# Context product taken for even tokens only, in a fused attention and gated recurrence kernel

### What is the reference?

```python
x = x + softmax((x + bias) @ f.T) @ f
ctx = causal_ema(x, tau_ctx)                    # h = alpha * h + x, token by token
wg = sigmoid(concat([x, ctx], -1) @ Wg.T + bg)
gated = x * wg
h1 = gelu(x @ Wn1.T + bn1)                      # exact gelu, 64 channels
mod = 0.5 + sigmoid(h1 @ Wn2.T + bn2)           # 32 modulations
traces = [causal_ema(gated * mod[..., d], tau_raws[d]) for d in range(32)]
temporal = einsum("dbtc,dc->btc", traces, softmax(blend, axis=0))
gate = sigmoid(temporal @ Wtemp.T + btemp)
soma = gelu(x @ Wsoma.T + bsoma)
out = (soma * gate) @ Wout.T
x = x + layernorm(out) * gamma + beta
```

### Which lines change?

The context itself is made: after x2 is turned into attP and its low part taken, VectorE scans attP in place, so that attP holds ctx. Of it only the even tokens are kept, rounded and low (ctxh, ctxl), and TensorE makes Wc ctx for them (`context_product`, 256 columns) in attP's second bank. ScalarE puts this product into tailP twice: as it is for the even tokens, and times alpha for the odd ones, since ctx[2i+1] = alpha ctx[2i] + x[2i+1]. TensorE then accumulates onto it Wx x for the even tokens and (Wx + Wc) x for the odd ones (`gate_sums`, Wa is the sum of the halves). For this x2h, x2l and everything made from them (soma's product, hidden layer) hold even and odd tokens apart, and are put back in order where they leave PSUM. The scan in tailP falls away. The order of calls changes on every engine; of these orders the diff below shows ScalarE's and TensorE's steady ones. VectorE's calls `context(k)` and `context_low(k)` after `x2_low`, ahead of `hidden_sum`.

```diff
@@ -88,6 +88,7 @@
         Wn1 = packed(2 * CT * D, CT, P)
         Ws = packed(PARTS[1], CT, D)
         Wo = packed(PARTS[2], CT, D)
+        Wa = packed(WC, CT, D)
...
@@ -134,10 +135,8 @@
         rowinv = sb("rowinv", [P, NB, ST])
         x2b = sb("x2b", [P, 2, NB, ST, D])
         x2T = sb("x2T", [P, CT, NB, S])
-        PAD = 2
-        x2hP, x2lP = sb("x2h", [P, CT, NB, PAD + S], F32R), sb("x2l", [P, CT, NB, PAD + S], F32R)
-        x2h, x2l = x2hP[:, :, :, PAD:], x2lP[:, :, :, PAD:]
-        before_h, before_l = x2hP[:, :, :, PAD - 1:PAD - 1 + S], x2lP[:, :, :, PAD - 1:PAD - 1 + S]
+        x2h, x2l = sb("x2h", [P, CT, 2, NB, S // 2], F32R), sb("x2l", [P, CT, 2, NB, S // 2], F32R)
+        ctxh, ctxl = (sb(n, [P, CT, NB, S // 2], F32R) for n in ("ctxh", "ctxl"))
...
@@ -169,6 +168,7 @@
         w4 = once[:, WC + S + 3 * P:WC + S + 3 * P + CT * P].rearrange("p (t r n) -> p t r n", r=REP, n=NT)
         blT = once[:, WC + S + 3 * P + CT * P:WC + S + 3 * P + CT * P + CT * NT].rearrange("p (t n) -> p t n", n=NT)
 
+        both_x = once[:, WC + S + 4 * P + CT * P:WC + S + 4 * P + CT * P + CT * D]
...
@@ -235,6 +237,14 @@
                 eng.wait_ge(s, value)
 
         HALVES = (1, 2, 3)
+
+        def by_parity(v):
+
+            return v.rearrange("p (b i q) -> p q b i", b=NB, q=2)
+
+        def parity(v):
+
+            return v.rearrange("p (q b i) -> p q b i", b=NB, q=2)
...
@@ -537,10 +545,11 @@
             def weights_high(i):
 
                 act.wait_ge(w_in[i], 16)
-                if i == 0:
-                    act.wait_ge(c_wg, 2)
                 if i == 2:
                     act.wait_ge(c_wo, CT)
+                if i == 0:
+                    act.wait_ge(c_wg, 1)
+                    act.copy(WH[:, WC:], both_x)
                 act.copy(WH[:, PARTS[i]:PARTS[i + 1]], raw[i]).then_inc(w_high[i], 1)
 
...
@@ -579,7 +588,7 @@
                     if not r:
                         return
                     need(act, soma_ps, s * 2 + t + 1)
-                    act.activation(soma[:, pr, t, :], tailP[:, t, :], ACT.Gelu,
+                    act.activation(by_parity(soma[:, pr, t, :]), parity(tailP[:, t, :]), ACT.Gelu,
                                    bias=bsC[:, t:t + 1]).then_inc(soma_sb, 1)
 
...
@@ -628,7 +637,7 @@
                     if r and not z:
                         act.wait_ge(soma_ps, 2)
                         act.wait_ge(g_dv, 2)
-                    act.copy(x2h[:, t], attP[:, t, :].rearrange("p (b s) -> p b s", s=S))
+                    act.copy(x2h[:, t], by_parity(attP[:, t, :]))
 
                 def x2_whole(t):
...
+                def context_high(k):
+
+                    if not a:
+                        return
+                    need(act, scan_dv, (s + 1) * 4 + (k + 1) * NB)
+                    need(act, cx_ps, (s + 1) * 2)
+                    act.copy(ctxh[:, k], attP[:, k, :].rearrange("p (b i q) -> p b i q", b=NB, q=2)[:, :, :, 0])\
+                       .then_inc(ctxh_sb, 1)
+
+                def context_put(e):
+
+                    if not a:
+                        return
+                    need(act, cx_ps, (s + 2) * 2)
+                    if not r:
+                        act.wait_ge(c_biasrow, 1)
+                    if z:
+                        need(act, y_dv, (s - 1) * 4 + 2 * e + 2)
+                    elif r:
+                        need(act, soma_sb, s * 2 + e + 1)
+                    c = attP[:, 1, e * S:(e + 1) * S]
+                    act.copy(tailP[:, e, 0:S], c)
+                    act.activation(tailP[:, e, S:], c, ACT.Copy, scale=alphaX[:, 0:1]).then_inc(put_sb, 1)
...
@@ -744,101 +777,115 @@
                         return
                     if not r:
                         act.wait_ge(c_halved, 3)
-                    need(act, scan_dv, (s + 1) * 4 + (t + 1) * NB)
+                    need(act, g_ps, (s + 1) * 2 + t + 1)
                     act.activation(tailP[:, t, :], tailP[:, t, :], ACT.Tanh, bias=bgC[:, t:t + 1],
                                    scale=0.5).then_inc(thG_act, 1)
...
             def steady(t):
 
+                t.sum_high(0)
+                t.sum_high(1)
                 t.exps(0)
-                t.sum_high(0)
                 t.exps(1)
-                t.sum_high(1)
                 t.soma_gelu(0)
-                t.soma_gelu(1)
                 t.prob_high(0)
                 t.prob_high(1)
+                t.soma_gelu(1)
                 t.temporal_tanh(0)
                 t.keep_gated(0)
                 t.temporal_tanh(1)
                 t.gated_high(0)
+                t.gated_high(1)
                 t.keep_gated(1)
-                t.next_keys_high()
-                t.gated_high(1)
                 t.x2_high(0)
                 t.x2_whole(0)
+                t.squares(0)
                 t.x2_high(1)
                 t.x2_whole(1)
-                t.squares(0)
+                t.context_high(0)
                 t.squares(1)
+                t.context_high(1)
                 t.variance()
                 t.hidden_shift()
                 t.hidden_gelu()
                 t.hidden_high()
+                t.context_put(0)
                 t.mods_tanh()
+                t.context_put(1)
                 t.keep_mods()
                 t.gate_tanh(0)
+                t.gate_tanh(1)
                 t.keep_turned_mods()
-                t.gate_tanh(1)
+                t.next_keys_high()
 
             with act.Fori(0, (PAIRS - 4) // 2) as i:
...
@@ -1098,6 +1147,7 @@
                     need(pe, x2l_dv, (s + 2) * 2)
                     if not r:
                         pe.wait_ge(c_wn1, 1)
...
@@ -1134,26 +1184,32 @@
                     pe.matmul(attP[:, 0, :], Wn2h[:, :], hs[:, :], start=True, stop=False)
                     pe.matmul(attP[:, 0, :], Wn2l[:, :], hs[:, :], start=False, stop=True).then_inc(m_ps, 1)
 
-                def gate_sums(e):
+                def context_product(e):
 
                     if not a:
                         return
                     if not r:
                         pe.wait_ge(w_low[0], 1)
-                        pe.wait_ge(c_biasrow, 1)
-                        pe.wait_ge(c_pad, 2)
-                    if not z:
-                        need(pe, x2T_sb, (s + 2) * 2)
-                        need(pe, x2l_dv, (s + 2) * 2)
-                    if z:
-                        need(pe, y_dv, (s - 1) * 4 + 2 * e + 2)
-                    elif r:
-                        need(pe, soma_sb, s * 2 + e + 1)
+                    need(pe, ctxl_dv, (s + 2) * 2)
                     for k in range(CT):
-                        thrice(tailP[:, e, :], blocks(Wg, CT + k, e), both(x2h, x2l, k), k == 0, False)
-                    for k in range(CT):
-                        ins = thrice(tailP[:, e, :], blocks(Wg, k, e), both(before_h, before_l, k),
-                                     False, k == CT - 1)
+                        ins = thrice(attP[:, 1, e * S:(e + 1) * S], blocks(Wg, CT + k, e), (ctxh[:, k], ctxl[:, k]),
+                                     k == 0, k == CT - 1)
+                    ins.then_inc(cx_ps, 1)
+
+                def gate_sums(e):
+
+                    if not a:
+                        return
+                    if not r:
+                        pe.wait_ge(c_wlow, 1)
+                    need(pe, put_sb, (s + 1) * 2 + e + 1)
+                    for q, w in enumerate((Wg, Wa)):
+                        for k in range(CT):
+                            h, l = x2h[:, k, q], x2l[:, k, q]
+                            at = blocks(w, k, e)
+                            for v, x in zip((at[0], at[1], at[0]), (h, h, l)):
+                                ins = pe.matmul(tailP[:, e, q * S:(q + 1) * S], v, x, start=False,
+                                                stop=(k == CT - 1 and x is l), skip_group_check=True)
                     ins.then_inc(g_ps, 1)
 
...
@@ -1161,14 +1217,15 @@
                     if not a:
                         return
                     need(pe, thM_sb, s + 2)
+                    need(pe, put_sb, (s + 2) * 2)
                     transposes(attP[:, 1], lambda i: thM[:, i * P:(i + 1) * P], mN_ps)
...
@@ -1247,57 +1308,59 @@
 
             def steady(t):
 
+                t.soma_sums(0)
+                t.near_unit(0)
                 t.scores(0)
-                t.near_unit(0)
                 t.near_unit(1)
                 t.scores(1)
                 t.near_unit(2)
-                t.soma_sums(0)
                 t.near_unit(3)
                 t.soma_sums(1)
+                t.near_unit(4)
+                t.turn_gated(0)
+                t.near_unit(5)
                 t.turn_prob(0)
-                t.near_unit(4)
-                t.near_unit(5)
                 t.turn_prob(1)
-                t.turn_gated(0)
+                t.near_unit(6)
                 t.temporal(0)
-                t.near_unit(6)
                 t.near_unit(7)
+                t.near_unit(8)
                 t.temporal(1)
```

(171 more changed lines are left out.)

223 lines of the change are left out of this document (117 added, 106 removed).

### What did one profiled run look like?

How to read it: one execution, slowest core, us unless ns; L and a number is a source line. 1 busy time by engine, 2 the same in 40 slices (tenths; PEclk the granted TensorE clock), 3 DMA queues, 4 the chain that set the end, 5 groups by cost and what they waited for, 6 DMA issues and landing times.

```text
span 636.1 us, 12042 instructions
## 1 busy us (share of the span) xinstructions
PE 619.9 (97%) x3692; PEld 548.6 (86%) x3692; DVE 557.9 (88%) x1084; ACT 344.4 (54%) x738; POOL 456.7 (72%) x333
## 2 busy tenths in 40 slices
PE   8898899999999999999999999999999999999995
PEld 6686798898989989898898989889898988889894
DVE  6899689898989989898997989899898989989987
ACT  5862364656546464654647465464745646464324
POOL 2438768859497795949769594976959597695881
PEclk9999899999999999999999999999999999999999
DMA  8610040314123030401313041121313113100001
GB/s 275 224 48 0 1 150 34 116 54 129 33 73 108 33 115 33 148 33 66 104 44 115 33 144 37 60 92 63 115 33 121 60 41 108 67 1 2 33 1 68
DMA packets 14928, 48.02 MB, mean 75 GB/s; under 512 B 1938, under 2 KB 2104, under 8 KB 14904
## 3 DMA queue, kind: packets, MB, share of 16 engines
q1 hardware_dynamic: 14904, 47.73, 22.3%
HBM read 39.30 MB, written 8.42 MB: 75 GB/s over the span
## 4 chain that ended last, share of the span: by engine, by line
PE 87%; DVE 6%; DMA 3%; issue 1%; POOL 1%; ACT 1%; SPq 0%; POOLq 0%; DVEq 0%; ACTq 0%
PE nearP L949 13%; PE tailP L915 11%; PE tailP L917 11%; PE tailP L916 11%; PE recP L1062 8%; PE attP L974 8%; PE attP L926 5%; PE recP L1120 3%; PE attP L915 2%; PE attP L916 2%; PE attP L917 2%; PE recP L926 2%; PE recP L1119 2%; PE recP L1123 2%; PE recP L1121 2%
## 5 line engine op out<-in xcount | busy, mean ns | idle before, releaser
L372 POOL TENSOR_TENSOR acc<-acc,prod 128x960 f32<-128x960 f32 (+14 forms) x240 | 293.3, 1222 | 71.0 <-DVE prod L1529 58.0
L1529 DVE TENSOR_TENSOR prod<-nearP,gT 128x384 f32<-128x384 f32 (+10 forms) x351 | 173.3, 513 | 13.6 <-PE nearP L949 12.1
L949 PE MATMUL nearP<-ms,near 128*128 128x256 f32 (+4 forms) x512 | 149.3, 364 | 2.4 <-DVE prod L1529 2.4
L949 PEld LDWEIGHTS nearP<-ms,near 128*128 128x128 f32 x512 | 88.9, 191 | 15.7 <-issue 3.3
L915 PE MATMUL tailP<-x2h,WH 128*128 128x512 f32 x192 | 77.2, 402 | 0.0
L917 PE MATMUL tailP<-x2l,WH 128*128 128x512 f32 x192 | 76.0, 396 | 0.0
L916 PE MATMUL tailP<-x2h,WL 128*128 128x512 f32 x192 | 75.9, 395 | 0.0
L1062 PE MATMUL recP<-gn,lv 128*128 128x256 f32 x256 | 63.6, 379 | 0.1
L379 POOL TENSOR_TENSOR rstd<-varE,negHalf 128x4 f32<-128x4 f32 x15 | 15.3, 1018 | 67.2 <-ACT varE L691 67.2
L974 PE MATMUL attP<-kT,xT 128*128 128x256 f32 x240 | 59.3, 392 | 2.5 <-DVE WL L1488 2.1
L974 PEld LDWEIGHTS attP<-kT,xT 128*128 128x128 f32 x240 | 45.6, 195 | 9.8 <-issue 2.3
(11 more groups left out here) (200 smaller groups left out, 1581.7 us busy)
## 6 DMA issues: line engine op xcount, KB each, us to landing
xT<-in_x_chn SPq DMA_DIRECT2D x16, 512.0 KB, 3.4
kT<-in_f_chn SPq DMA_DIRECT2D x16, 512.0 KB, 5.3
kn<-in_f_pos SPq DMA_DIRECT2D x16, 512.0 KB, 3.3
xn<-in_x_pos SPq DMA_DIRECT2D x16, 512.0 KB, 3.4
out<-y SPq DMA_DIRECT2D x15, 512.0 KB, 2.7
bias<-bias_rows SPq DMA_DIRECT2D x15, 256.0 KB, 4.5
prod<-in_weights SPq DMA_DIRECT2D x1, 640.0 KB, 6.8
acc<-in_weights SPq DMA_DIRECT2D x1, 512.0 KB, 6.6
```

The source lines that it names most:

```text
L372: pool.tensor_tensor(d, d, src, ALU.add).then_inc(near_pool, 1)
L949: ins = pe.matmul(p[:, at:at + CHN * k], near[:, j, t * P:(t + 1) * P], ms[:, pr, :].rearrange("p (c k) -> p c k", k=CH)[:, :, 0:k], start ...
L1529: dve.tensor_tensor(dst, src, gv, ALU.mult).then_inc(near_dv, 1)
```

### How long did it take before?

| | |
|---|---|
| time, median of 3 runs | 641.39 us (641.2 to 642.74) |
| the profiled execution | 638.04 us, span 636.1 us, mean granted TensorE clock 0.994 |
| TensorE matmul busy | 619.9 us, 97%, 3692 matmuls |
| TensorE weight load busy | 548.6 us, 86% |
| VectorE busy | 557.9 us, 88% |
| ScalarE busy | 344.4 us, 54% |
| GpSimd busy | 456.7 us, 72% |
| chain that ended last | TensorE 87%, VectorE 6%, DMA 3%, the rest 1% each or less |

### What was predicted before the run?

The prediction took TensorE, busy for 37.40 of 37.4 us a pair, to set the time: 641.4 - 21.5 for its columns + 3 for waits and the first pairs = 623 us, range 615 to 638.

### Faster or slower?

New time over old: 0.9681, so faster.

The changed kernel takes 621.34 us (619.02 to 622.39) against 641.3 us: a ratio of 0.9681, 95% interval 0.9649 to 0.9713. Its profiled execution took 621.56 us, that of before 638.04 us, so the two traces differ by 16.5 us (16.3 us in the spans) where the medians differ by 20.0 us. The profiled execution is thus one of its fastest, and what the others did in the 2 to 3 us more, no trace shows.

A forecast was written before the change was run, and what follows sets the result against it.

The forecast's parts named there:

- TensorE's columns: Gate sums on TensorE: 24 x 0.233 = 5.6 us becomes 36 x 0.118 = 4.25 us, 21.5 us less over 16 pairs.
- given back: 2 to 4 us lost again to waits for a VectorE 94% busy and in the two first pairs.
- the first pairs: Two first pairs: added chain and extra weight rounding less well hidden, within the 2 to 4 us taken back.
- ScalarE's and VectorE's new work: Off TensorE, a pair: ScalarE's copies and puts add 2.3 us, VectorE's two subtractions 0.8 us; both still fit, VectorE barely.
- the longer chain through attP: From x2 to the turned modulation: exceeds 37.4 us, paces pairs at say 38 us, time 651 us; slower given 0.09.

### Why was the prediction right, and where it was off?

The forecast was 623 us (615 to 638) and the kernel took 621.34 us, against 641.3 us before. The mechanism was right; that the total came within 2 us is in part luck. By the traces TensorE's columns gave 23.8 us, where 21.5 were forecast, and 7.7 us were given back, where 2 to 4 were forecast; the rest of the agreement is that the medians differ by 20.0 us and the two traces by 16.5.

- **Main cause: TensorE's columns.** The argument was that TensorE is busy for all of a 37.40 us period, that a matmul's time goes with its columns even at 256, and that the gate falls from 24 matmuls of 512 columns to 36 of 256. All three are shown. In the changed kernel the gate takes 4.21 us of TensorE a pair where it took 5.70, and the period fell from 37.40 to 36.20 us. With the context product made twice, which puts back just the 3072 columns and nothing else, the changed kernel took 642.83 us, where the kernel before took 640.41 us beside it (ratio 1.0022, 0.9997 to 1.0048). With that, the new order of calls, the scan's new place and the accumulation onto ScalarE's copies are together shown to give nothing on balance without the fewer columns.
- **The size of this term was a little low**: 1.35 us a pair forecast, 1.49 measured. The forecast took 0.233 us for every matmul of the kernel before, 5.59 us in all; they took 5.70, since the first matmul of its first sum came 0.32 us ahead of the second. The 36 short ones took 4.21 us where 4.25 were forecast.
- **What is given back in the steady pairs was put down to the wrong engine.** The forecast had 2 to 4 us back, from a VectorE busy for 94% of a period and from the first pairs. VectorE is busy for 93%, and its new work costs the period next to nothing: without its two new subtractions the kernel took 620.5 us, at a period of 36.17 us. What TensorE waits for is ScalarE, busy for only 63% (22.98 of 36.23 us), whose gelu of soma ends too late: behind four exponentials and a table load of 1.28 us, it holds the bank into which TensorE's first temporal product goes. With that product one near matmul (a short product of the recurrences) later the kernel took 617.88 us and the period 35.96 us. VectorE has a part in it all the same: ahead of its last two exponentials ScalarE waits 0.65 us for VectorE's row maxima, and what an earlier one would give was not measured. Busy share did not tell which engine would be waited for; the order of calls ahead of one instruction did.
- **ScalarE's and VectorE's new work was sized nearly rightly.** ScalarE went from 20.88 to 22.98 us a period (2.3 forecast), VectorE from 33.15 to 33.72 (0.8 forecast; the instructions overlap a little). VectorE's subtractions are shown to stay hidden. ScalarE's new work was not taken away by itself; it is not what makes the gelu late, or not alone, since the same gelu held TensorE by 0.31 to 0.45 us a pair in the kernel before with six matmuls left out, where none of this work is.
- **The first pairs gave back more than forecast**: 3.9 us, where the 2 to 4 us were for them and the steady pairs together. Up to the third hidden layer the gates of two pairs had been made, 3.0 us less on TensorE, and the point came 0.9 us later: 3.9 us lost. In this stretch TensorE waits 3.90 us for the low part of the first context, and the matmuls of 256 columns behind it start 0.21 us apart, not 0.12. Granted clock of the changed kernel in the wait and behind it:

```profile
28.60:32.49 3.89, 0.00 (x1) 0.03 (x1) 3.89 (x8) 2.04 (x6) 0.00 (x0) 0.87 0.00 0
32.49:38.20 5.71, 5.71 (x23) 5.02 (x24) 5.49 (x12) 4.56 (x11) 2.37 (x1) 0.50 0.32 116
```

- **The account of the spans.** 16 x 1.49 = 23.8 us from the columns, less 13 x 0.29 = 3.8 in the steady pairs and less 3.9 in the first pairs, is 16.1 us; the spans differ by 16.3 us. The two losses are what is missing between starts, not prices found by themselves; of the 3.8 us, 3.1 came back with the one move in TensorE's order.
- **The rival, that the longer chain through attP would pace the pairs at 38 us, did not come**: in the steady part the trace marks no wait of TensorE but the one for the gelu. The chain was also taken too long: the context product in it takes 1.40 us (12 matmuls of 256 columns), not 2.8.
- **What the forecast did not see**: it took the columns as all of the matter, as if any order would turn them into time. The kernel before with six matmuls of 512 columns a pair left out, in its old order, took 635.1 us and not the 618 to 620 us of its lost columns. It reached the third hidden layer 8.9 us later than the kernel before, as TensorE waited and then ran at half clock for some 20 us, and its period was 36.55 us and not 36.0, with TensorE idle for 0.3 to 0.45 us ahead of the same gelu's bank. With only VectorE's eight small copies moved to the set-up and the temporal product one near matmul later it took 621.31 us. So the columns are needed for the gain, and an order without long stalls in the first pairs is needed to have all of it, which the new order is.

The move of the small copies in itself is not what the changed kernel lives on: with them back at their old place it took 621.59 us, as GpSimd happens to be idle there. Which part of the 13.8 us of the two moves together belongs to the small copies was not measured singly; the period shows 0.22 us a pair for the temporal product, which leaves the 11.1 us of the first pairs for the copies, if the other move changed nothing there. Why the slow clock lasted some 20 us in the kernel with fewer columns and some 7 us in the kernel before is open, and so are the 3.5 us by which the medians differ more than the traces.

### What carries over to other kernels?

When one engine is busy for all of a steady period, count what its instructions take there by the distance of their starts, and work that moves to engines with room can be free there, as VectorE's two subtractions were, though not in the first pairs. Then go through the places where that engine takes over a bank from another one: an engine at 63% can hold it, and one call moved by one place gave 3.5 us here. When work is taken away and less time comes back than was counted, look at the start of the program for waits, and at the granted clock behind them.

### What did the runs show of the hardware that was not expected?

- **A small copy of VectorE can wait for a whole instruction of GpSimd.** A copy of 32x16 from SBUF to SBUF took 0.16 us with GpSimd idle and about 1.5 us beside it, and then ended with GpSimd's instruction (at 57.17 and 58.8 us in the kernel before; with the copies put back late in the changed kernel only the first waited, until 62.63 us). The Trainium skill, "SBUF — State Buffer", section "Who interferes with whom", says that VectorE's copies in a two-port mode and GpSimd's instructions take a shared pair of ports for a whole instruction, the other one being blocked. The times above agree with that rule; the mode of these copies stands in no trace.
- **Half clock behind a wait.** TensorE waited 3.90 us in the first pair of the changed kernel and was then granted 0.50, which is 1.2 GHz, for the next 5.7 us, with matmuls of 256 columns 0.21 us apart in place of 0.12. In the kernel before with six matmuls a pair left out, shorter waits (the longest 2.44 us) were followed by about 20 us of it, and TensorE, which had mostly short matmuls of the recurrences to do, was busy for all of 10.6 us within them:

```profile
66.40:77.00 10.60, 10.60 (x48) 10.39 (x46) 5.95 (x12) 3.25 (x6) 5.15 (x7) 0.50 0.00 0
```

Waits and clock together put its third hidden layer 8.9 us later than in the kernel before, which had some 7 us of half clock.

- **ScalarE's copy with a scale costs more than the plain copy**: in the changed kernel the put with a scale for each partition takes 456 ns, the plain one 358 ns, both 128x256 from PSUM to PSUM.
